# Cross-attention with an exact row maximum: value projections, maxima and searches issued in another order

## What was changed

Three groups of edits. In the first pass all thirteen V units are issued at step 20, ahead of K units 4 to 7, where V7 to V12 came at steps 35 to 45 among the searches of the first quad; the second batch's statistics are taken by VectorE behind K unit 3 (before: behind K unit 7), and its `refine` behind K unit 7 (before: at steps 36 and 37). In the last batch each quad's chain of the maximum runs at once behind its last search (before: a link behind each of the next searches), and the load of quad 1's maxima is issued ahead of quad 3's fourteen transfers of K rows. In every step of all batches the order on TensorE becomes search, search, A, B, where it was search, A, search, B.

```diff
--- before.py
+++ after.py
@@ -105,14 +105,11 @@
 UNITS = [(step, name.strip("-").rstrip("0123456789"), int(name.strip("-").lstrip("XTKVQPOAFM")), batch_ahead(name))
          for step, names in sorted(SIDES.items()) for name in names.split()]
 
-FIRST_STEP = {"QT": 0, "QP": 0, "K": 20}
-FIRST_V = 7
+FIRST_STEP = {"QT": 0, "QP": 0, "K": 20, "V": 20}
 
 
 def first_step(unit):
 
-    if unit[1] == "V":
-        return 21 if unit[2] < FIRST_V else 35 + 2 * (unit[2] - FIRST_V)
     return min(FIRST_STEP.get(unit[1], STEPS), unit[0])
 
 
@@ -184,7 +181,7 @@
             return n
     return None
 
-PE_ORDER = "fAfBf"
+PE_ORDER = "ffAB"
 
 
 QUAD_DMAS = QUAD * len(K_ROWS) + 2
@@ -520,9 +517,11 @@
             sp.wait_ge(bias_stored, DMA)
 
             def body(b):
+                if b == B - 1:
+                    load_neg(b, 1)
                 if exists(b):
                     load_k(b, QUADS - 1)
-                if exists(b):
+                if exists(b) and b < B - 1:
                     load_neg(b, 1)
                 if b == -1:
                     load_q(0)
@@ -921,6 +920,10 @@
                         dve.wait_ge(neg_stored[(quad - 1) % QUADS], DMA * ((quad - 1) // QUADS + 1))
                     nc.vector.transpose(neg_turned[:, :], neg_parts[:, :].bitcast(F32)).then_inc(max_turned, 1)
 
+            def chained(nb, nq):
+
+                return nb == B - 1 or nb == 0 and nq == 0
+
             def split_weights():
 
                 for n in range(2):
@@ -1020,13 +1023,9 @@
 
             def normalisation(n, k):
 
-                if not exists(n):
+                if not exists(n) or n == 1:
                     return []
                 pieces = []
-                if n == 1:
-                    if k in (REFINE_STEP, REFINE_STEP + 1):
-                        pieces += [lambda i=i: refine(n, 2 * (k - REFINE_STEP) + i) for i in range(2)]
-                    return pieces
                 if k == STATS_FROM:
                     wait(dve, normed, SC * n)
                 if STATS_FROM <= k < STATS_FROM + SC:
@@ -1059,20 +1058,22 @@
 
                         if n == FINDS - 1:
                             split_max(nb, nq, 0)
-                            if nb == 0 and nq == 0:
+                            if chained(nb, nq):
                                 for link in range(1, LINKS):
                                     split_max(nb, nq, link)
-                        elif n < LINKS - 1 and (nb > 0 or nq > 1):
-                            split_max(nb - (nq == 0), (nq - 1) % QUADS, n + 1)
+                        elif n < LINKS - 1 and QUADS * nb + nq > 0:
+                            of, quad = nb - (nq == 0), (nq - 1) % QUADS
+                            if not chained(of, quad):
+                                split_max(of, quad, n + 1)
                         if pieces:
                             pieces.pop(0)()
-                    if b == B - 1 and k == LAST_SEARCH:
-                        for link in range(1, LINKS):
-                            split_max(b, QUADS - 1, link)
                     for unit in side_units(b, k):
                         take(*unit)
+                        if unit[0:3] == ("K", PIECES - 1, 0):
+                            second_statistics()
                         if unit[0:3] == ("K", 2 * PIECES - 1, 0):
-                            second_statistics()
+                            for link in range(4):
+                                refine(1, link)
                     if mixed_copy(b, k):
                         of, q = mixed_copy(b, k)
                         quad = QUADS * of + q
```

## The program it belongs to

```python
B, Tt, D = hidden_states.shape              # 8, 256, 256
a = _layer_norm(audio_kv, ln_gamma, ln_beta)            # 8 x 1601 x 256
Q = (hidden_states @ Wq.T).reshape(B, Tt, HEADS, HEAD_DIM).transpose(0, 2, 1, 3)
K = (a @ Wk.T).reshape(B, Ta, HEADS, HEAD_DIM).transpose(0, 2, 1, 3)
V = (a @ Wv.T).reshape(B, Ta, HEADS, HEAD_DIM).transpose(0, 2, 1, 3)
scores = jnp.einsum('bhtd,bhsd->bhts', Q, K) * scale
scores = jnp.where(mask, scores, jnp.float32(-jnp.inf))
attn = jax.nn.softmax(scores, axis=-1)
out = jnp.einsum('bhts,bhsd->bhtd', attn, V)
out = out.transpose(0, 2, 1, 3).reshape(B, Tt, D) @ Wo.T
return hidden_states + jnp.tanh(gate) * out
```

## The kernel as it stood

| what | value |
| --- | --- |
| time, median of three runs | 828.91 us (823.05 to 832.42) |
| profiled execution: its time, its span | 828.86 us, 826.7 us |
| busy in the span: TensorE, VectorE, ScalarE, GpSimd | 96%, 77%, 71%, 42% |
| busy in 200 to 300 us: TensorE, VectorE, ScalarE | 100.00, 81.79, 77.33 us of 100 |
| TensorE busy and granted clock, 40 to 60 us | 9.78 us of 20, 0.62 |
| the same, 60 to 80 us | 16.70 us of 20, 0.50 |
| the same, 200 to 700 us | all of it, 1.00 |
| the same, 740 to 780 us | 37.67 us of 40, 0.79 |

### One profiled run, no edit

The page is one execution under the profiler, slowest core; times in us unless marked ns, Lnnn a source line. Parts: engine busy times, 40 slices in busy tenths (PEclk is TensorE's granted clock), DMA queues, the critical chain, the costliest instruction groups (busy, mean ns, idle before and its releaser), DMA issues.

```text
span 826.7 us, 19761 instructions
## 1 busy us (share of the span) xinstructions
PE 792.9 (96%) x7517; PEld 537.7 (65%) x7517; DVE 634.2 (77%) x1379; ACT 587.0 (71%) x1109; POOL 343.8 (42%) x344
## 2 busy tenths in 40 slices
PE   5958999999999999999999999999999999998997
PEld 4834666666676666666677667666676666665554
DVE  6647779778887879778897879878897777787651
ACT  4600777778677877788687877788677877776585
POOL 6437430784229640684219640684219730110000
PEclk9855899999999999999999999999999999998799
DMA  4850757146660857246670857245680746335000
GB/s 146 194 84 12 115 155 109 34 68 133 113 121 2 123 151 121 39 63 127 121 125 2 122 148 116 49 61 110 129 135 2 115 76 99 53 55 72 15 16 13
DMA packets 49885, 73.28 MB, mean 89 GB/s; under 512 B 13160, under 2 KB 43384, under 8 KB 49792
## 3 DMA queue, kind: packets, MB, share of 16 engines
q1 hardware_dynamic: 49104, 72.03, 48.9%
q10 hardware_dynamic: 688, 0.00, 0.0%
HBM read 25.78 MB, written 6.87 MB: 39 GB/s over the span
## 4 chain that ended last, share of the span: by engine, by line
PE 90%; DVE 3%; SPq 2%; issue 2%; DMA 1%; ACT 1%; ACTq 0%
PE mixed L734 24%; PE found L710 20%; PE sides L420 19%; PE scores L686 13%; PE sides L629 3%; PE sides L665 2%; PE found L715 2%; SPq L499 2%; PE sides L648 2%; PE scores L420 2%; DVE piece_max L893 1%; PE sides L653 1%; DMA text<-in_x 1%; DVE audio L430 1%; PE sides L641 1%
## 5 line engine op out<-in xcount | busy, mean ns | idle before, releaser
L893 DVE TENSOR_REDUCE piece_max<-found 128x1 f32<-128x512 f32 x768 | 501.9, 683 | 124.4 <-PE found L710 121.4
L860 ACT ACTIVATE probs<-scores 128x512 f32<-128x512 f32 x811 | 441.2, 597 | 149.7 <-PE scores L686 143.1
L686 PE MATMUL scores<-q_rows,k_rows 51*128 51x256 f32 x1622 | 316.9, 313 | 2.7 <-DMA q_rows<-neg_scratch 2.3
L710 PE MATMUL found<-k_rows,q_rows 51*128 51x512 f32 x768 | 295.2, 464 | 14.0 <-issue 9.1
L710 PEld LDWEIGHTS found<-k_rows,q_rows 51*128 51x128 f32 x768 | 145.0, 192 | 141.6 <-DVE piece_max L893 96.5
L734 PE MATMUL mixed<-probs,v_rows 128*17 128x256 f32 x3328 | 226.6, 387 | 0.4 <-ACT probs L860 0.4
L686 PEld LDWEIGHTS scores<-q_rows,k_rows 51*128 51x128 f32 x1622 | 209.6, 188 | 9.1 <-ACT probs L860 3.4
L430 POOL TENSOR_SCALAR audio<-audio,mean_var,rstd 128x256 f32<-128x256 f32 x91 | 110.2, 1221 | 32.0 <-DVE rstd L1005 29.5
L734 PEld LDWEIGHTS mixed<-probs,v_rows 128*17 128x17 f32 x3328 | 74.9, 97 | 70.9 <-ACT probs L860 2.3
L1117 POOL TENSOR_TENSOR rstd<-var_eps,minus_half 128x13 f32<-128x13 f32 x8 | 19.6, 2456 | 151.5 <-DVE var_eps L989 151.5
L1153 POOL CAST audio_hi<-audio_t 128x512 fp32r<-128x512 f32 (+1 forms) x49 | 27.7, 565 | 90.1 <-ACT audio_t L810 90.1
(11 more groups left out here) (112 smaller groups left out, 777.5 us busy)
## 6 DMA issues: line engine op xcount, KB each, us to landing
k_rows<-k_parts SPq DMA_DIRECT2D x360, 100.1 KB
audio<-in_ctx SPq DMA_DIRECT2D x24, 512.0 KB, 5.7
q_rows<-q_scratch SPq DMA_DIRECT2D x48, 128.0 KB, 4.3
q_scratch<-q_parts SPq DMA_DIRECT2D x8, 512.0 KB, 7.1
k_rows<-v_rows SPq DMA_DIRECT2D x24, 100.1 KB
text<-in_x SPq DMA_DIRECT2D x8, 256.0 KB, 2.8
residual<-in_x SPq DMA_DIRECT2D x8, 256.0 KB, 4.3
out_dram<-result SPq DMA_DIRECT2D x8, 256.0 KB, 2.7
```

The source lines that it names most:

```text
L686: mm = nc.tensor.matmul(score_bank(b, at)[:, T * j:T * (j + 1)], k_rows[first:first + ALL_ROWS, 2 * q + j, P * c:P * (c + 1)], q_rows[firs ...
L710: mm = nc.tensor.matmul(bank[:, 0:FIND], q_rows[rows, b % 2, pair, P * c:P * (c + 1)], k_rows[rows, pair, FIND * piece:FIND * (piece + 1)] ...
L860: nc.scalar.activation(probs[:, k % PROBS, 2 * T * half:2 * T * (half + 1)], score_bank(b, at), ACT.Exp)\
L893: last = nc.vector.tensor_reduce(piece_max[:, q % 2, row, piece:piece + 1], bank[:, 0:FIND], AX.X, ALU.max)
```

## On the chip

Run time went up by 0.89%.

The changed kernel takes 834.48 us (median of 20 runs, 831.88 to 836.71), the kernel before in the same comparison 826.95 us (20 runs, 823.05 to 832.65): ratio 1.0089, 95% interval 1.0071 to 1.0108. It is slower by 0.9%, and the forecast was 1.4% faster.

A forecast was written before the change was run, and what follows sets the result against it. TensorE was taken to bound the middle, waits the first pass and last batch. 829 - 6 (first pass) - 7 (last batch) + 1 (middle) = 817 us, expected between 805 and 832; faster by over 1% with 0.65.

The forecast's parts named there:

- the new order leaves TensorE's time per step alone: Middle: the rows' halves appear to run as separate queues, each with one search and two scores in either order.
- 1 us for VectorE: Middle: a second free bank is asked for 0.34 us sooner, which VectorE will sometimes miss; 1 us added in all.
- The middle's term: Middle: TensorE's time per step unchanged, 1 us added in all for VectorE sometimes missing the sooner bank.
- The strongest way to the other side: Middle: halves don't pass freely; a score pair runs uncovered, 0.1 us in some 400 steps, 40 us, 857 us; slower: 0.15.
- The row that the forecast read this from: Middle step before: three score matmuls start before the second search, so one of B passed a search issued before it.
- The first pass, 6 us: First pass: six V units leave the searches, two steps falling from 3.8 to 2.8 us each time; 6 us gained.
- The last batch, 7 us: Last batch: quad 1's maxima no longer queue behind K rows; 2.33 us wait and 5 us of lower clock, together 7 us.

## Looking back

### Why the prediction was wrong

**The main cause.** In each step TensorE runs two searches, whose maxima VectorE takes, and two pairs of score matmuls, A and B, whose exponentials ScalarE takes. The scores have two PSUM banks, one for pair A and one for pair B, and a pair of the next step can't be computed before ScalarE has taken the exponential of this one. The old order computed pair A beside the first search: its second matmul started 0.23 us into the step, and the two exponentials ran from 0.63 to 1.72 us. With both searches ahead, pair A's matmuls start at 0.34 and 0.46 us, and the exponentials run from 0.83 to 1.92 us. The shorter steps take 1.65 us, so pair B's bank is free 0.27 us into the next step, and the last score of the next step starts some 0.28 us after that, at 0.54 us in place of 0.46. In the changed kernel 105 of the 115 late steps (last score over 0.5 us into the step) have that score start 0.27 to 0.30 us after the end of an exponential. From 13% the late steps go to 48%, the mean stretch of searches and scores from 0.694 to 0.750 us, a batch of 52 steps from 93.4 to 96.2 us, and the seven batches ahead of the last from 654.7 to 674.8 us: +20.1 us.

It was tried from both sides. In the changed kernel, ScalarE's exponential of pair A over half of its columns (the rest left stale) brought a batch back to 93.4 us with the new order in place; with the old order put back, the same exponential taken in four pieces, 0.18 us longer and nothing left out, brought it to 96.4 us. Maxima over half of the columns, which free the search banks sooner, left it at 96.0 us. The halved exponential also gains in the old order, 93.4 to 92.2 us a batch, and this fits the same cause: by the time at which the exponentials end in steps that are not late, a batch takes 92.2 us (1.51 us), 93.4 us (1.70 to 1.72 us) or 96.0 to 96.4 us (1.91 to 1.92 us), in either order. With the old order alone put back the kernel took 810.06 us; the new order alone, in the kernel before, took 846.44 us.

**The step that failed: "the new order leaves TensorE's time per step alone", plus 1 us for VectorE.** TensorE's own work does take the same time: where nothing is waited for, searches and scores take 0.66 us in either order. The forecast asked what the order asks of VectorE (a second search bank, sooner) and never what it gives ScalarE (the first scores, later). ScalarE stands in it only as near 80% busy, with no term in the sum. But ScalarE and TensorE hand two banks to and fro, and the slack of that loop was about 0.11 us in the short steps: a bank freed 0.06 us into a step lets the last score start at 0.34 us, and it is wanted at 0.45. The order made ScalarE 0.2 us later. The middle's term was +1 us and measured +20.1 us. VectorE's own share, by the halved maxima, is at most 0.2 us a batch, 1.4 us in seven, so the 1 us for it was about right; the term for ScalarE was missing.

**The strongest way to the other side: the two halves of the rows don't pass each other, 857 us.** Pairs A and B use different halves of TensorE's rows, and the forecast feared that one would wait for the other. The kernel was slower, but not by this. The halves do pass: in 233 of 259 middle steps of the changed kernel the first score of pair B starts ahead of the second of pair A, which was issued before it. The 0.1 us a step that was named there would have shown in every step; 52% of the steps are not late at all. The row that the forecast read this from shows it by a hair only: of three scores of 0.28 us merged over 0.61 us the last started at 404.21, 0.01 us ahead of the second search. The conclusion held, and its clear evidence came only with the new order.

**The first pass, 6 us: right in kind, too small.** With the V units (pieces of V's projection) moved from among the first searches into the idle time ahead of them, which fell from 9.15 to 3.09 us, the first scores start at 74.1 us in place of 82.8, a gain of 8.8 us; the first search starts at 50.5 us in place of 49.9. Two steps with four searches were put at 4 x 0.69 = 2.8 us; without V units they take 2.4 us (21 searches in 12.75 us), since a maximum overlaps the next one's start (18 of them, 0.68 us each, in 10.86 us). From the 3.83 us of before (0.77 + 0.69 + 0.79 + 1.58) that is 1.4 us in each of six pairs of steps, 8.4 us. Two of the runs, with the old order and the exponential halved or taken in four, have the same work ahead of the first scores and started them at 70.4 us; why 3.5 us sooner than with the order put back alone is open.

**The last batch, 7 us: right in size, less sure in cause.** It fell by 6.4 us, and by 9.5 us with the old order put back (79.8 us). The wait of 2.33 us, of the second quad's scores for their maxima, is gone, and the clock of that quad is 1.00 in place of 0.70, as the forecast had it. But with the new order alone, and the loads as they were, the batch also fell by 6.4 us: the wait shrank to 0.28 us, and the clock stayed up. So the gain goes with the missing wait, however it went away. What the moved load and the chain of maxima did each was not separated.

The two ends together gave 15.2 us, and the order took 20.1 us: 826.7 - 15.2 + 20.1 = 831.6 us, the span measured. Without the order, and without its 1 us in the sum, the forecast of 816 us would have been near the 810.06 us of that kernel.

### What to carry to other kernels

When instructions on the busiest engine are put in another order, price not only that engine and the one that feeds it, but every engine that receives something later, and follow the buffer that it hands back: with two banks, 0.2 us at the start of a 1.65 us loop was more than all its slack. An engine at 77% busy is no evidence of slack in a loop; take the end of its work in one step and the time at which the next step wants the bank, from two adjacent steps of the timeline. And to show that a late buffer is the cause, make it late in the good order as well as early in the bad one: the run that only shortened the exponential would not have settled it, as it gained 1.25 us a batch in the old order too.

### What the runs showed of the hardware that was not expected

Matmuls on different halves of the rows start out of the order in which they were issued. Pairs A and B were issued as A, A, B, B; four scores fill 0.40 us in the changed kernel's timeline, at 0.28 us each, so all start within 0.12 us, two by two. In 233 of 259 middle steps the first of B starts ahead of the second of A: on average of these 0.01 us after the first of A, and the second of A 0.13 us after it. The Trainium skill, page "TensorE: Matmul & The Clock Gate", section "The mechanism", says that only weight loads are pulled ahead and that matmuls keep the program's order in start and end. The starts in this trace differ from that (its ends are modelled), and the time fits the starts: searches and scores that wait for nothing take 0.66 us with both searches ahead, as they do with one.

TensorE's busy time hid the whole loss. It is 100.00 us of each 100 us from 200 to 700 us in both traces, and the list of TensorE's waits for the changed kernel puts only 0.5 us down to ScalarE's exponentials ahead of scores, all of it in the last batch; a wait of 0.08 us seems to lie under the modelled end of the matmul in front. The weight loads of the scores do show it. Their lines on the pages of the kernel before and of the changed one (count, busy us, mean ns, idle us ahead of them, and the part of it that ended with ScalarE's exponentials):

```profile
L686 PEld LDWEIGHTS scores<-q_rows,k_rows 51*128 51x128 f32 x1622 | 209.6, 188 | 9.1 <-ACT probs L860 3.4
```

```profile
L685 PEld LDWEIGHTS scores<-q_rows,k_rows 51*128 51x128 f32 x1622 | 183.2, 186 | 19.3 <-ACT probs L859 8.3
```

Between 210 and 690 us the list of the weight loads' waits has no such wait before and 20 after. The share of the weight loads moved too: 68.95 us of 200 to 300 us before, 67.39 us after (with 990 and 978 matmuls). The Trainium skill, page "Perfetto Trace Analysis", section "Identifying the Most-Contended Engine", calls the matmuls' busy share a poor measure of how close TensorE is to its limit and points to the weight loads' share instead, beside the arithmetic done; these two numbers agree.
